# Broadcasting matmuls that contract over 128 partitions instead of 48

## The diff under test

`select_r` and `bc` have 128 partitions instead of 48, and the matmul that broadcasts a row of B reads all of them. `bc` is set to zero once at the start, by a copy of a zeroed buffer, so its rows from 48 on add nothing to the sum. The copies that fill `bc` for each chunk still write rows 0 to 47.

```diff
-        select_r = sb("select_r", [48, NSTATE], F32R)
+        select_r = sb("select_r", [P, NSTATE], F32R)
...
-        bc = sb("bc", [48, 2, TOK], F32R)
+        bc = sb("bc", [P, 2, TOK], F32R)
...
-        SETUP_DVE = 13
+        SETUP_DVE = 14
...
-                pe.matmul(b_ps[:], select_r[:, n:n + 1].to_broadcast([48, P]), bc[0:48, q, :],
+                pe.matmul(b_ps[:], select_r[:, n:n + 1].to_broadcast([P, P]), bc[:, q, :],
                           start=True, stop=True).then_inc(b_ready, 1)
...
-            dve.tensor_copy(select_r[:], pc("select", 0, NSTATE, rows=48)).then_inc(setup["dve"], 1)
+            dve.tensor_copy(select_r[:], pc("select", 0, NSTATE)).then_inc(setup["dve"], 1)
+            dve.wait_ge(setup["dve"], 1)
+            dve.tensor_copy(bc[:], decay[:, 0]).then_inc(setup["dve"], 1)
```

## The computation

```python
x_dbl = jnp.einsum('ble,fe->blf', x_conv, W_xp)
dt_lo, Bm, Cm = jnp.split(x_dbl, [dt_rank, dt_rank + d_state], axis=-1)
dt = jax.nn.softplus(jnp.einsum('blr,er->ble', dt_lo, W_dt) + b_dt)
dA = jnp.exp(dt[..., None] * A)
dBx = dt[..., None] * Bm[:, :, None, :] * x_conv[..., None]
...
h = dA_t * h + dBx_t          # for every t, with 16 states n
y_t = jnp.einsum('ben,bn->be', h, C_t)
```

## The kernel as it stood

| what | us |
|---|---|
| time, median of three | 1868.38 |
| the profiled execution: its own time | 1872.92 |
| the profiled execution: its span | 1871.1 |
| busy over the span: PE, PEld, DVE, ACT, POOL | 1713.2, 1213.9, 1492.1, 1550.3, 1331.6 |
| busy from 200 to 1650 us (1450 us): PE, DVE, ACT, POOL | 1392.57, 1245.52, 1314.03, 1134.90 |
| granted TensorE clock, 200 to 1650 us (1 is full) | 0.98 |
| `b_ps` matmuls (L577), 256 of them: shortest, median, longest | 0.467, 0.497, 0.794 |
| VectorE idle until a `b_ps` matmul (L1321) | 33.6 |

### Profiler output for the unedited kernel

How to read it: one execution, slowest core, us unless ns; L and a number is a source line. 1 busy time by engine, 2 the same in 40 slices (tenths; PEclk the granted TensorE clock), 3 DMA queues, 4 the chain that set the end, 5 groups by cost and what they waited for, 6 DMA issues and landing times.

```text
span 1871.1 us, 32124 instructions
## 1 busy us (share of the span) xinstructions
PE 1713.2 (92%) x11432; PEld 1213.9 (65%) x11432; DVE 1492.1 (80%) x2279; ACT 1550.3 (83%) x2339; POOL 1331.6 (71%) x743
## 2 busy tenths in 40 slices
PE   6457789999999999999999999999999999998997
PEld 2124456677766767677666767677676767777886
DVE  4888888888878898888878888788889898885321
ACT  4456588999979899898989999898989898987652
POOL 0998787787877878687878878688787877795000
PEclk8566799999999999999999999999999999999999
DMA  3111111111101211111111211121121211120000
GB/s 157 40 57 52 56 52 57 47 57 43 61 25 51 63 52 62 43 58 41 36 57 53 63 47 57 36 63 33 49 63 52 63 47 47 39 63 1 7 6 7
DMA packets 47194, 91.88 MB, mean 49 GB/s; under 512 B 5424, under 2 KB 5424, under 8 KB 46768
## 3 DMA queue, kind: packets, MB, share of 16 engines
q1 hardware_dynamic: 47024, 89.66, 15.2%
HBM read 84.92 MB, written 4.72 MB: 48 GB/s over the span
## 4 chain that ended last, share of the span: by engine, by line
PE 55%; ACT 24%; issue 9%; DVE 7%; POOL 4%; ACTq 0%; DVEq 0%; POOLq 0%
PE y_ps L399 18%; PE a_ps L546 6%; ACT hid L853 5%; ACT decay L844 5%; PE b_ps L577 4%; PE a_ps L450 3%; ACT L853 3%; PE h_ps L389 3%; ACT L844 3%; PE f_ps L389 2%; POOL state L1518 2%; PE a_ps L435 2%; DVE state L1328 2%; PE h_ps L391 2%; PE h_ps L390 2%
## 5 line engine op out<-in xcount | busy, mean ns | idle before, releaser
L1518 POOL TENSOR_TENSOR state<-state,c_all 128x1024 f32<-128x1024 f32 x256 | 624.1, 2443 | 268.2 <-DVE state L1328 242.6
L1328 DVE TENSOR_TENSOR_SCAN state<-decay,in_ps 128x1024 f32<-128x1024 f32 x256 | 584.6, 2284 | 58.0 <-ACT decay L844 30.9
L1527 POOL TENSOR_TENSOR ysum<-ysum,state 128x1024 f32<-128x1024 f32 x256 | 607.3, 2372 | 12.2
L399 PEld LDWEIGHTS y_ps<-w2s,hid 128*128 128x128 f32 x4096 | 497.2, 192 | 80.3 <-issue 65.8
L399 PE MATMUL y_ps<-w2s,hid 128*128 128x128 f32 x4096 | 527.3, 278 | 11.2 <-DVE acc L1304 11.2
L844 ACT ACTIVATE decay<-dt,par 128x504 f32<-128x504 f32 x512 | 338.0, 705 | 21.5 <-DVE state L1328 20.3
L1321 DVE TENSOR_TENSOR in_ps<-b_ps,du 128x1024 f32<-128x1024 f32 x256 | 313.1, 1223 | 35.9 <-PE b_ps L577 33.6
L853 ACT ACTIVATE hid<-h_ps,par 128x512 f32<-128x512 f32 x256 | 176.7, 690 | 75.7 <-PE h_ps L391 70.4
L1304 DVE SCALAR_TENSOR_TENSOR acc<-y_ps,par,acc 128x128 f32<-128x128 f32 x448 | 125.4, 342 | 100.6 <-PE y_ps L399 100.6
L853 ACT ACTIVATE hid<-f_ps,par 128x512 f32<-128x512 f32 x256 | 176.0, 688 | 23.5 <-PE f_ps L391 21.0
L577 PE MATMUL b_ps<-bc,select_r 48*128 48x512 f32 x256 | 134.4, 525 | 57.1 <-DVE in_ps L1321 56.9
(11 more groups left out here) (129 smaller groups left out, 2696.2 us busy)
## 6 DMA issues: line engine op xcount, KB each, us to landing
c_all<-c_rows SPq DMA_DIRECT2D x256, 256.0 KB, 3.4
xt<-x_t SPq DMA_DIRECT2D x16, 256.0 KB, 3.3
ctxs<-ctx_t SPq DMA_DIRECT2D x16, 256.0 KB, 3.6
xtok<-x_tok SPq DMA_DIRECT2D x16, 256.0 KB, 4.2
out<-acc SPq DMA_DIRECT2D x16, 256.0 KB, 4.8
hid<-w SPq DMA_DIRECT2D x1, 2048.0 KB, 9.7
w2s<-w SPq DMA_DIRECT2D x1, 2048.0 KB, 14.1
par<-params SPq DMA_DIRECT2D x1, 1005.5 KB, 4.9
```

What stands on the lines that cost most here:

```text
L399: mm = pe.matmul(y_ps[:, t * P:(t + 1) * P], hid[:, u % HID_RING, t * P:(t + 1) * P], w2s[:, u * D:(u + 1) * D], start=j == 0, stop=j == H ...
L1328: dve.tensor_tensor_scan(state_of(S, n).rearrange("p h t -> p (h t)"), decay[:, n % DECAY_RING].rearrange("p h t -> p (h t)"), in_ps[:].re ...
L1518: pool.tensor_tensor(h, h, c_all[:, n % C_RING, :].unsqueeze(1).to_broadcast([P, HALVES, TOK]), ALU.mult).then_inc(prod_done, 1)
L1527: pool.tensor_tensor(ysum[:, q], ysum[:, q], state_of(S, n), ALU.add).then_inc(add_done, 1)
```

## Timing with the edit

The kernel now needs 2.6% less time.

| kernel | median us | ratio to the kernel before, 95% interval |
|---|---|---|
| before, the four runs beside it | 1868.85 | |
| changed | 1821.37 | 0.9744 (0.9727 to 0.9761) |

The change saves 47.5 us. First the page of the kernel after: busy us and share by engine, then the chain that ended last by engine, which stands against the earlier trace rows.

A forecast was written before the change was run, and what follows sets the result against it. The prediction took TensorE as the fullest engine, with 55% of the chain that ended last. From 1868 us it took off 46 for the broadcasts' stalls and added 1 for the copy: 1823 us, range 1793 to 1851.

The forecast's parts named there:

- a drain: At each change of row count in TensorE's matmuls, the array was said to empty and the weights to load in the open.
- 48-row broadcasts cost 0.40 us more than their streaming: Around a broadcast between f32r matmuls, three steps were read as 1.09 us where ordinary ones would be 0.69.
- the row count was to blame: Making the broadcast 128 rows should remove about 0.20 us on each side with a full 128x128 neighbour.
- Its rival: Replicated weights or the type cause the broadcast's stall: nothing removed, about 1870 us with the copy; no chance of its own given.
- 4.4 us a chunk, 70 us in all: TensorE's saving around a chunk's 16 broadcasts, and over 16 chunks.
- all three of its terms: Per chunk: two broadcasts between f32r neighbours at 0.40 us, eight beside an f32 one about 0.30, six half narrow 0.20.
- absorb a third: ScalarE, 91% busy in the steady part, and the waits for it should take up a third of TensorE's 70 us.
- 46 us arrive: Of TensorE's 70 us saving, about 46 us was to reach the kernel's end.
- the copy of zeros 1 us: VectorE's copy at the start was to add about 1 us.

## Looking back

### Why the prediction was right, and where its terms were off

**The main cause.** The kernel takes 47.5 us less because TensorE no longer stalls around its 256 broadcasts. A matmul over 48 rows among matmuls over 128 makes it lose time twice, once on each side: where the step between full matmuls of 512 columns is 0.23 us, the steps are 0.33 us ahead of the broadcast, 0.42 us behind it and 0.34 us after that. At each switch the next weights load in the open instead of behind a running matmul, and about 0.10 us (0.33 against 0.23) passes ahead of the load. The prediction calls this a drain; the trace shows the gap and not what the engine does in it. Contracting over 128 rows takes no longer to stream and has no switch. With all else as in the changed kernel, 48 rows took 1869.95 us and 64 rows 1868.7, while 80 rows took 1824.06 and 128 rows 1821.37: the boundary lies between 64 and 80 rows. That it is the switch and not the short matmul was shown by issuing each broadcast of 48 rows twice: the second added 0.23 us, what a matmul of 128 rows takes, and TensorE's busy time rose by 57 us over the kernel before (60 over the changed kernel with single broadcasts of 48 rows), not by the 108 of 0.42 us each. The granted clock is not the cause: over the profiled span it was 0.955 with 48 rows and 0.954 with 80, and the spans were 1869.6 and 1820.3 us.

The Trainium skill's page TensorEngine Tiling (Array Packing) has, under Available Configurations, row modes of 128, 64 and 32 and says, under Key Properties, that switching the mode drains the engine. The traces fit it, with 0.40 us for a lone broadcast between full ones. The Trainium skill's page TensorE: Matmul & The Clock Gate, in Part 3, The mechanism, says in its list of what overlaps that a weight load overlaps running matmuls only where their row groups differ. Its paragraph above that list also lets a load go ahead into the background weight buffer. The traces speak against the list taken by itself, since a load for 128 rows began 0.24 us ahead of its matmul (1021.90 and 1022.14 us in the kernel before), behind another of 128 rows.

**The prediction held that 48-row broadcasts cost 0.40 us more than their streaming, and that the row count was to blame.** Right, as above. Its rival, that the replicated weights or the type cause the stall, falls: both are unchanged in the kernel after, and its broadcast follows an f32r matmul by 0.23 us.

**It sized TensorE's saving at 4.4 us a chunk, 70 us in all.** The busy time fell by 71.0 us, of which up to about 4 us can be the clock (0.955 granted over 1871.1 us, 0.956 over 1820.2; an estimate from these). By the medians of the starts between 200 and 1600 us the saving is about 4.3 us a chunk, so the total was right, but all three of its terms were off by 0.13 to 0.15 us a chunk, two too high and one too low, and mostly cancelled; that is luck. Of the two broadcasts between f32r matmuls, put at 0.40 us each, only one gained that. The other gained about 0.3, as the matmul behind it waited for ScalarE to free its bank and still began together with its load. Eight have an f32 matmul beside them and no narrow one, and were put at 0.30 each. They gained 0.32 to 0.39 in six places and nothing in two: there the broadcast waits for VectorE, or the matmul behind it for ScalarE, and the wait took up what the stall gave. Six were taken to have one side that is narrow (weights of at most 64 columns) and put at 0.20. They gained 0.19 to 0.20 in five places and 0.38 in one, where the neighbour is a transpose whose weights are 8 columns wide and which behaves as a full one.

**It let ScalarE, and the waits for it, absorb a third, and 46 us arrive.** From the first broadcast to the last it is 1650.6 us before and 1602.8 after: 47.8 of the 71 arrive, and the medians of the runs differ by 47.5. The size was right, but that it would be a third was a guess: ScalarE's 91% in the steady part says that it is nearly full, and no step leads from there to a third. Busy time by engine between 200 and 1600 us, for the kernel before and then the kernel after (length, then PE, PEld, DVE, ACT, POOL with their instructions, granted clock, DMA share, GB/s):

```profile
200.00:1600.00 1400.00, 1346.08 (x9201) 962.72 (x9200) 1198.38 (x1827) 1267.06 (x1906) 1096.30 (x601) 0.98 0.17 51
```

```profile
200.00:1600.00 1400.00, 1327.20 (x9480) 992.16 (x9480) 1246.52 (x1903) 1308.18 (x1979) 1133.11 (x626) 0.99 0.17 52
```

In the same 1400 us TensorE now does 3% more matmuls (9480 against 9201), ScalarE is at 93% instead of 91%, and TensorE stands idle for 73 us instead of 54. The granted clock is 0.98 and 0.99 in this stretch, and 0.955 and 0.956 over the whole spans, so it explains a small part at most. Over the whole span TensorE's busy time fell by 71.0 us and its idle time rose by 20.1 (157.9 to 178.0), which leaves 50.9 us of the profiled span. What the waits are after the change (engine, operation and line that waited, what for, us in total, times, longest; 200 to 1600 us of the kernel after):

```profile
PEld h_ps L389 <- ACT hid L853: 27.4, 64, 1.2
...
PEld f_ps L389 <- ACT hid L853: 23.7, 41, 1.1
```

The hidden layer's matmuls wait for ScalarE to free the bank. Over the whole run those two waits grew from 23.1 and 21.3 us to 35.1 and 25.3, by 16 us together, while ScalarE's own wait for `h_ps` fell from 70.4 to 51.3. TensorE's wait for VectorE to free the broadcast's bank grew too, from 56.9 to 63.8 us. That this waiting is where the lost third went is read from the traces and not shown: no run took ScalarE's work away to test it. The conversion is not the same everywhere: widening only six of a chunk's 16 broadcasts, chosen for a neighbour taken as narrow, shortened those stretches by 22 us in sum, TensorE's busy time by 13.5 and the kernel by about 9 (6 to 12).

**It gave the copy of zeros 1 us.** With only the matmul put back to 48 rows, the kernel took 1.0011 times the time before (1.0001 to 1.002). That is about 2 us, 0.2 to 3.7, for the copy and the wider buffers together, and 1 us lies within it. The copy itself is one VectorE record of 0.67 us.

### What to carry to other kernels

Look at the starts of a small matmul and its neighbours: where its weight load begins together with it, in a stream where loads otherwise run ahead, it is paying for a switch, not for its size. Here padding the contraction from 48 to 128 rows with zeros cost nothing in streaming and saved 2.6%, and 80 rows did nearly as well (1824.06 us). The busy time of the matmul's own group does not show such a stall; here it stayed at 134 us. Where the engine that is freed is not alone on the chain, expect part of the saving only: here two thirds.

### What was not expected of the hardware

- A contraction over 80 rows behaved as one over 128 in every step (0.23 us behind its neighbour, busy time 1645.8 against 1642.2 us), and one over 64 as one over 48 (1711.4 against 1709.5). The count in between is open.
- Neighbours with weights of 64 columns kept a stall on that side (0.33 us from the broadcast to the next matmul, against 0.23 between full ones). A transpose with weights of 8 columns did not: there the stretch around the broadcast shrank by 0.38 us, as between full ones.
